# Row sums of four heads at once in 32-column tiles, and the inverse spread from PSUM

## What was changed

The row sums of a step's two pairs are made in one go, one step later: four matmuls with 32 columns of ones, each into 32 partitions of `bank_d`. The inverse is made once a step for all four heads. ScalarE copies the whole bank into two inverse tiles in SBUF, in which half of the partitions hold their own head, and VectorE copies four blocks of 32 partitions from PSUM over the other half. The two products with the raw output then run in place in SBUF. `psum` has room for four heads, and the inverse lies in its second half. The output projection's first part moves from unit 6 to unit 7 and the following ones by one unit, and unit 6 of even g isn't held any more. The maxima move to partitions 96 to 127, so that their tiles fit beside other data, and the output at the very end projects the earlier pairs ahead of the last row sums.

```diff
+    MAX_ROW = 96
...
-    cos, sin, ident, ones = kept.cos, kept.sin, kept.ident, sb("ones", [P, HD])
+    cos, sin, ident, ones = kept.cos, kept.sin, kept.ident, sb("ones", [P, 32])
...
-    psum = sb("psum", [P, 2, L])
-    outs = sb("outs", [P, 4, L])
-    rden, o_raw, o = outs[:, 0], outs[:, 1], outs[:, 2:4]
+    psum = sb("psum", [P, G, L])
+    inverse, o = psum[:, 2:4], sb("o", [P, 3, L])
+    rden = inverse[:, 0]
+    TILE = (0, 64, 32, 96)
+    MOVED = ((0, 0, 32), (0, 64, 96), (1, 32, 0), (1, 96, 64))
...
-    HELD = ((2, 3, 6, 7), (1, 2, 4, 5), (2, 3, 6, 7), (1, 2, 5))
+    HELD = ((2, 3, 7), (1, 2, 4, 5), (2, 3, 7), (1, 2, 5))
...
-        def output_lo(r, half, slot):
+        def output_lo(r, raw, slot):
             pool.wait_ge(oh_done, r + 1)
-            pool.tensor_tensor(ol[:, slot], o[:, half], oh[:, slot].bitcast(F32), ALU.subtract).then_inc(ol_done, 1)
+            pool.tensor_tensor(ol[:, slot], o[:, raw], oh[:, slot].bitcast(F32), ALU.subtract).then_inc(ol_done, 1)
 
         def add_weights(s, u):
 
             n, kt, r = UNITS * s + u, u % TT, 2 * s + u // TT
+            sums = psum[:, 0:2] if u < TT else psum[:, 2:4]
             if kt == 1:
                 pool.wait_ge(exp_done, n + 1)
-                if past(r, 1):
-                    pool.wait_ge(den_mm, r)
-                pool.tensor_tensor(psum[:], p[:, 0], p[:, 1], ALU.add).then_inc(psum_done, 1)
+                if isinstance(s, int) and s == 0 and u == 1:
+                    pool.wait_ge(w_lo, 1)
+                if past(s, 1):
+                    if u < TT:
+                        pool.wait_ge(den_mm, s)
+                    else:
+                        pool.wait_ge(o_done, 2 * s)
+                pool.tensor_tensor(sums, p[:, 0], p[:, 1], ALU.add).then_inc(psum_done, 1)
             elif kt > 1:
                 pool.wait_ge(exp_done, n + 1)
                 pool.wait_ge(psum_done, 3 * r + kt - 1)
-                pool.tensor_tensor(psum[:], psum[:], p[:, kt], ALU.add).then_inc(psum_done, 1)
+                pool.tensor_tensor(sums, sums, p[:, kt], ALU.add).then_inc(psum_done, 1)
...
+        def place_inverse(s):
+
+            act.wait_ge(newton_done, s + 1)
+            for half in range(2):
+                act.activation(inverse[:, half], bank_d[:], ACT.Copy).then_inc(placed_done, 1)
...
                     if u == 0 and (past(b, 1) or g > 0):
-                        output_raw(2 * s - 1)
+                        output_raw(s - 1, g - 1, 1)
+                    if u == 1 and (past(b, 1) or g > 0):
+                        invert(s - 1)
...
-                    if u == 2 and (past(b, 1) or g > 0):
-                        invert(2 * s - 1)
-                    if u == (3 if g == 2 else 2) and (past(b, 1) or g > 0):
-                        output_hi(2 * s - 2, 0, (2 * g - 2) % OT, *before)
...
-                    if u == 4 and (past(b, 1) or g > 0):
-                        output_hi(2 * s - 1, 1, (2 * g - 1) % OT, *before)
+                    if u == 2 and (past(b, 1) or g > 0):
+                        place_inverse(s - 1)
+                    if u == 5 and (past(b, 1) or g > 0):
+                        for half in (1, 0):
+                            output_hi(2 * s - 1 - half, raw_slot(g - 1, half), (2 * g - 2 + half) % OT, *before)
                     if u == 4:
-                        output_raw(2 * s)
-                    if u == 6:
-                        invert(2 * s)
+                        output_raw(s, g, 0)
...
-        def normalize(r, half):
-
-            dve.wait_ge(rden_done, r + 1)
-            dve.tensor_tensor(bank_d[:], bank_d[:], rden[:], ALU.mult).then_inc(first_done, 1)
-            dve.wait_ge(first_done, r + 1)
-            dve.scalar_tensor_tensor(out=bank_d[:], in0=bank_d[:], scalar=-2.0, in1=rden[:], op0=ALU.add,
+        def newton(s):
+
+            dve.wait_ge(rden_done, s + 1)
+            dve.tensor_tensor(bank_d[:], bank_d[:], rden, ALU.mult).then_inc(first_done, 1)
+            dve.wait_ge(first_done, s + 1)
+            dve.scalar_tensor_tensor(out=bank_d[:], in0=bank_d[:], scalar=-2.0, in1=rden, op0=ALU.add,
                                      op1=ALU.mult).then_inc(newton_done, 1)
-            dve.wait_ge(newton_done, r + 1)
-            dve.wait_ge(raw_done, r + 1)
-            if past(r, 2):
-                dve.wait_ge(ol_done, r - 1)
-            dve.scalar_tensor_tensor(out=o[:, half], in0=bank_d[:], scalar=-1.0, in1=o_raw[:], op0=ALU.mult,
-                                     op1=ALU.mult).then_inc(o_done, 1)
+
+        def spread(s):
+
+            dve.wait_ge(placed_done, 2 * (s + 1))
+            for half, src, at in MOVED:
+                dve.tensor_copy(inverse[at:at + 32, half], bank_d[src:src + 32, :]).then_inc(moved_done, 1)
+
+        def normalize(s, g):
+
+            dve.wait_ge(moved_done, 4 * (s + 1))
+            for half in (1, 0):
+                raw = o[:, raw_slot(g, half)]
+                dve.wait_ge(raw_done, 2 * s + half + 1)
+                dve.scalar_tensor_tensor(out=raw, in0=inverse[:, half], scalar=-1.0, in1=raw, op0=ALU.mult,
+                                         op1=ALU.mult).then_inc(o_done, 1)
...
-                    if g % 2 == 1 and u < 3:
-                        add_part(g, u + 1)
+                    if g % 2 == 1 and u < TT:
+                        add_part(g, u)
                     n = u - (1 if g == 2 else 0)
                     if n in (0, 1) and rotates(b, g):
                         sum_queries(s + 2, n)
-                    if u in (0, 2) and g == 2 and not is_last(b):
-                        sum_keys(b + 1, u // 2)
+                    if u in (0, 5) and g == 2 and not is_last(b):
+                        sum_keys(b + 1, u // 5)
                     if u in (3, 4) and g == 1 and not is_last(b):
                         turn_keys(b + 1, u - 3)
+                    if u == 2 and (past(b, 1) or g > 0):
+                        newton(s - 1)
                     if u == 3 and (past(b, 1) or g > 0):
-                        normalize(2 * s - 1, 1)
+                        spread(s - 1)
+                    if u == 4 and (past(b, 1) or g > 0):
+                        normalize(s - 1, g - 1)
                     n = u - (5 if g == 1 else 4)
                     if n in (0, 1) and projects(b, g):
                         turn_queries(s + 3, b + (g + 3) // KV, (g + 3) % KV, n)
-                    if u == 7 and g % 2 == 0:
-                        add_part(g, 0)
-                    if u == 7:
-                        normalize(2 * s, 0)
 
         batches(dve, body)
-        normalize(2 * STEPS - 1, 1)
+        newton(STEPS - 1)
+        spread(STEPS - 1)
+        normalize(STEPS - 1, KV - 1)
...
-        def row_sums(r, transposed):
-
-            pe.wait_ge(psum_done, 3 * (r + 1))
-            if past(r, 1):
-                pe.wait_ge(o_done, r)
-            if transposed is not None:
-                pe.wait_ge(neg_lo, transposed + 1)
-            for j in range(2):
-                last = pe.matmul(bank_d[j * HD:(j + 1) * HD], ones[:], psum[:, j], start=True, stop=True)
+        def row_sums(s, transposed):
+
+            pe.wait_ge(psum_done, 6 * (s + 1))
+            if past(s, 1):
+                pe.wait_ge(moved_done, 4 * s)
+            if transposed:
+                pe.wait_ge(neg_lo, s + 2)
+            for h in range(G):
+                last = pe.matmul(bank_d[TILE[h]:TILE[h] + 32], ones[:], psum[:, h], start=True, stop=True)
             last.then_inc(den_mm, 1)
...
-                    if g % 2 == 1 and u < 2:
-                        output_part(g, u + 2)
+                    if g % 2 == 1 and u < 3:
+                        output_part(g, u + 1)
...
-                    if u in (6, 7) and g % 2 == 0:
-                        output_part(g, u - 6)
+                    if u == 7 and g % 2 == 0:
+                        output_part(g, 0)
...
-                    if u == odd_sums(g) and g % 2 == 0 and (past(b, 1) or g > 0):
-                        row_sums(2 * s - 1, None)
-                    if u == even_sums(g) and g % 2 == 1:
-                        row_sums(2 * s, s + 1 if nxt or g < KV - 1 else None)
+                    if u == sums_unit(g) and g % 2 == 0 and (past(b, 1) or g > 0):
+                        row_sums(s - 1, True)
                     upto = UNITS * g + u - (0 if (g, u) == (1, 3) and nxt else 1)
...
-                    if u == odd_sums(g) and g % 2 == 1:
-                        row_sums(2 * s - 1, None)
-                    if u == even_sums(g) and g % 2 == 0:
-                        row_sums(2 * s, s + 1)
+                    if u == sums_unit(g) and g % 2 == 1:
+                        row_sums(s - 1, True)
 
         batches(pe, body)
         weighted_values(B - 1, KV - 1, UNITS - 1)
-        row_sums(2 * STEPS - 1, None)
-        last_output()
+        last_output((0, 1))
+        row_sums(STEPS - 1, False)
+        last_output((OT - 1, OT - 2))
```

(126 more changed lines are left out.)

## What the kernel has to compute

```python
q = q * cos + _rotate_half(q) * sin
k = k * cos + _rotate_half(k) * sin
attn = jnp.einsum('bhqd,bhkd->bhqk', q, k) / math.sqrt(HD)
attn = attn + slopes[None, :, None, None] * rel[None, None, :, :]
attn = jax.nn.softmax(attn, axis=-1)
out = jnp.einsum('bhqk,bhkd->bhqd', attn, v)
out = out.transpose(0, 2, 1, 3).reshape(b, l, H * HD)
return out @ Wo
```

## Baseline

| what | before |
|---|---|
| median of 3 runs | 1145.04 us (1143.19 to 1145.13) |
| time of the profiled execution | 1142.94 us |
| its span | 1141.2 us |
| TensorE matmul busy | 1083.3 us, 95% |
| VectorE busy | 833.5 us, 73% |
| GpSimd busy | 744.9 us, 65% |
| ScalarE busy | 557.7 us, 49% |

### Profiler output for the unedited kernel

The page is one execution under the profiler, slowest core; times in us unless marked ns, Lnnn a source line. Parts: engine busy times, 40 slices in busy tenths (PEclk is TensorE's granted clock), DMA queues, the critical chain, the costliest instruction groups (busy, mean ns, idle before and its releaser), DMA issues.

```text
span 1141.2 us, 17895 instructions
## 1 busy us (share of the span) xinstructions
PE 1083.3 (95%) x5456; PEld 716.6 (63%) x5456; DVE 833.5 (73%) x1249; ACT 557.7 (49%) x816; POOL 744.9 (65%) x405
## 2 busy tenths in 40 slices
PE   3889998799999999999999999999999999999997
PEld 3889996545656565656565656565656666566554
DVE  7999985678777776777677776777677777767642
ACT  4746543345454545444544454445444545454553
POOL 3466635367766776677667766676667666867765
PEclk8999998699999999999999999999999999999998
DMA  5533236654445544554455436543654274516400
GB/s 198 187 109 115 89 111 148 139 139 98 98 105 147 116 89 103 147 116 97 98 133 124 107 82 149 121 102 75 156 120 111 56 175 104 126 44 145 101 2 19
DMA packets 86427, 128.37 MB, mean 112 GB/s; under 512 B 27498, under 2 KB 45420, under 8 KB 85872
## 3 DMA queue, kind: packets, MB, share of 16 engines
q1 hardware_dynamic: 86240, 126.81, 45.7%
q10 hardware_dynamic: 144, 1.05, 0.3%
HBM read 22.43 MB, written 16.78 MB: 34 GB/s over the span
## 4 chain that ended last, share of the span: by engine, by line
PE 76%; DVE 4%; issue 2%; DMA 1%; POOL 1%; ACT 0%; SPq 0%; DVEq 0%; POOLq 0%
PE a_bank_o L1346 20%; PE a_bank_s L1332 12%; PE a_bank_m L1307 10%; PE a_bank_s L1333 10%; PE a_bank_f L1270 8%; PE a_bank_f L89 7%; PE a_bank_d L1357 5%; PE a_bank_f L1258 2%; DVE kept_work L1117 1%; DVE a_mx L1140 1%; DVE kept_work L1132 1%; DMA a_q<-kept_qs 1%; POOL a_psum L956 0%; PE a_bank_m L1280 0%; PE a_bank_s L1280 0%
## 5 line engine op out<-in xcount | busy, mean ns | idle before, releaser
L1140 DVE TENSOR_REDUCE a_mx<-a_bank_m 128x2 f32<-128x1024 f32 x251 | 306.3, 1220 | 222.2 <-PE a_bank_m L1307 222.2
L1062 ACT ACTIVATE a_p<-a_bank_s 128x1024 f32<-128x1024 f32 x256 | 262.5, 1025 | 352.0 <-PE a_bank_s L1333 351.3
L956 POOL TENSOR_TENSOR a_psum<-a_psum,a_p 128x1024 f32<-128x1024 f32 x128 | 308.5, 2410 | 28.4 <-ACT a_p L1062 22.7
L952 POOL TENSOR_TENSOR a_psum<-a_p 128x1024 f32<-128x1024 f32 x64 | 157.2, 2456 | 243.3 <-PE a_bank_d L1357 129.9
L1346 PE MATMUL a_bank_o<-a_p,a_v 128*64 128x512 f32 x1024 | 250.7, 605 | 0.1
L1332 PE MATMUL a_bank_s<-a_q,a_k 68*128 68x512 f32 x512 | 219.2, 428 | 2.6 <-DVE a_mx L1140 1.4
L1333 PE MATMUL a_bank_s<-a_q,a_k 128*128 128x512 f32 x512 | 204.2, 399 | 0.0
L1332 PEld LDWEIGHTS a_bank_s<-a_q,a_k 68*128 68x128 f32 x512 | 97.4, 190 | 134.5 <-issue 85.4
L1307 PE MATMUL a_bank_m<-a_k,a_q 66*128 66x512 f32 x502 | 166.4, 413 | 16.0 <-DVE a_mx L1140 14.7
L1346 PEld LDWEIGHTS a_bank_o<-a_p,a_v 128*64 128x64 f32 x1024 | 63.4, 136 | 120.0 <-issue 116.9
L1307 PEld LDWEIGHTS a_bank_m<-a_k,a_q 66*128 66x128 f32 x502 | 91.0, 193 | 48.3 <-DVE a_mx L1140 25.9
(11 more groups left out here) (194 smaller groups left out, 1658.9 us busy)
## 6 DMA issues: line engine op xcount, KB each, us to landing
a_q<-kept_qs SPq DMA_DIRECT2D x128, 256.0 KB, 4.4
kept_work<-kept_qs SPq DMA_DIRECT2D x128, 128.0 KB, 2.3
a_q<-kept_qs SPq DMA_DIRECT2D x128, 128.0 KB, 2.3
a_k<-kept_work SPq DMA_DIRECT2D x96, 128.0 KB, 4.0
kept_xT<-scratch_xt SPq DMA_DIRECT2D x8, 1024.0 KB, 5.1
kept_qs<-in_x SPq DMA_DIRECT2D x8, 512.0 KB, 4.1
scratch_xt<-xTh SPq DMA_DIRECT2D x8, 512.0 KB, 4.5
scratch_xt<-xTl SPq DMA_DIRECT2D x8, 512.0 KB, 5.2
```

Source lines behind the costliest of these rows:

```text
L952: pool.tensor_tensor(psum[:], p[:, 0], p[:, 1], ALU.add).then_inc(psum_done, 1)
L956: pool.tensor_tensor(psum[:], psum[:], p[:, kt], ALU.add).then_inc(psum_done, 1)
L1062: act.activation(p[:, kt], bank_s[:], ACT.Exp).then_inc(exp_done, 1)
L1140: dve.tensor_reduce(mx[:, parity, 2 * i:2 * i + 2], bank[:], axis=AX.X, op=ALU.max).then_inc(max_done, 1)
```

## Timing with the edit

Slower: a run takes 12.7% more time than it did.

The changed kernel takes 1290.12 us (1289.77 to 1290.96) against 1144.3 us for the kernel before in the same comparison, a ratio of 1.127 with a 95% interval of 1.124 to 1.130. It is 146 us slower; I had forecast 15 us faster.

What follows compares the result with a forecast made beforehand. The prediction took TensorE to bound the attention half: 1145 us, less 18 us of TensorE work, plus 3 us for VectorE's delays, gives 1130 us, range 1116 to 1143 us.

Steps and rivals of the forecast that it cites:

- Four 32-column tiles side by side: Row sums on TensorE: four 32-column tiles run at once, about 0.9 us paid once a step, 57 us becomes about 28 us.
- the tiling change: TensorE's matmuls: each change of tiling costs 0.15 to 0.2 us; one more a step, about 5 us over 32 steps.
- The expected gain of some 20 us on TensorE: Cheaper row sums, less extra tiling changes and fewer joined value groups, leave TensorE about 18 us shorter.
- TensorE bounds the kernel, so its saved work is saved time: Attention half: TensorE sets the time, so its 18 us of saved work come off the 1145 us total.
- VectorE: 3 us for its delays: Units 3 and 4: VectorE's copies and products delay the maxima, whose single bank passes delay to TensorE; 3 us allowed.
- Nothing for the end: End of the kernel: no extra time, as a longer inverse chain meets less work on GpSimd.
- The strongest way to slower: Row sums: tiles don't overlap beyond two, still 57 us, plus tiling changes and VectorE's delays, about 1156 us; slower overall 0.12.

## Review

### Why the prediction was wrong

**The main cause.** TensorE was 95% busy and is 87% busy: it waits in three new kinds of places in each batch, and each wait comes from where the change put work in the programs of the other engines. With all three taken away (the output projection reads weight tiles that are always there and stands at its old units, and ScalarE makes no copies) the kernel took 1159.8 us instead of 1290.1 us, so they make 130 of the 146 us.

- The output projection in the last unit of even steps needs the attention output of the step before. The inverse is now made once a step, and from it follow copies, products, rounding and two subtractions on GpSimd, each behind other work. In one batch the last of these, the low part of the output, was ready at 775.0 us and the projection began at 775.07 us. With a projection that waits for nothing the kernel took 1234.8 us, 55 us less.
- The projections moved one unit later run into the query and key projections, which use the same two banks. A bank is freed by an addition that VectorE does behind a maximum. The move alone, made in the kernel before, gave 1184.3 us, 40 us more. In the changed kernel it is 46 us of the 130 by difference, if the three parts add up; no run took it alone out of that kernel.
- ScalarE's copies of the inverse stand ahead of the exponential in its program and wait up to 4.0 us for the Newton step, which VectorE does behind other work. Without them the kernel took 1261.6 us, 29 us less.

The waits themselves are only part of this. After a wait of 3.18 us for an exponential the granted clock was 0.55 over the next 7.5 us, and the same matmuls took 4.45 us at full clock in the kernel that only moves the projections. Over the whole span the same 5456 matmuls kept TensorE busy for 1122 us at a mean granted clock of 0.943 in the changed kernel, and for 1071 us at 0.979 with the three waits away. So some 50 of the 130 us are matmuls that ran longer, and some 80 us are idle time. The changed grouping of the matmuls is in the 50 us too.

**Four 32-column tiles side by side.** The prediction had four such tiles run at once, so that the row sums of a step are paid once and not twice. Right: four heads cost 1.00 us where two cost 1.01 us, and by difference the tiling change 0.14 us. The expected gain of some 20 us on TensorE can be seen as 0.86 us a row sum where no new wait stands in the same unit, but a busy TensorE was no longer what set the time.

**TensorE bounds the kernel, so its saved work is saved time.** This is the step that failed: the sum took the saved matmul time off the total and allowed 3 us for new waits of TensorE, and the three kinds of waits cost 130 us. The step held for the kernel before and was taken over for a kernel in which the order of work on all engines had changed. I priced work and tiling changes, but never walked the new chain, from row sums to the projection that needs them, through the units of each engine.

**VectorE: 3 us for its delays.** The 3 us were for copies and products that delay the maxima. That is too small, and for only one of the routes. I foresaw the single bank of the maxima but not that ScalarE waits for the Newton step, nor that TensorE waits for the accumulator addition. The copies took 0.69 us each (I had 0.6) and the products 0.79 us (I had 1.55), so the work was not underpriced. It came at the wrong moment. With the three waits gone, leaving out VectorE's copies as well gave another 11.9 us, and at 1147.9 us 25 us were still missing to the 1123 us that I then expected from the row sums. By the trace these lie mostly in units 5 to 7, where a rotated query or a maximum stands behind the two products or a moved key sum in VectorE's program; no run moved those.

**Nothing for the end.** The prediction gave the end of the kernel no extra time. From the end of the last row sums to the end of the last addition it took 8.5 us (1129.27 to 1137.73 us) and takes 13.7 us (1271.08 to 1284.80 us), so this term should have been 5 us.

**The strongest way to slower** was named as four tiles that don't overlap, at 1156 us. They overlap; the time went past 1156 us by waits that the prediction did not have.

### What to carry to other kernels

Before you count saved matmul time in a kernel whose engines run fixed programs in step, follow the lengthened chain unit by unit to its first reader, and ask at each engine what stands behind the instruction that will wait. An instruction that waits for another engine must not stand ahead of one whose data is ready, if the busiest engine needs that one next. Moving work by one unit changes which of its neighbours share its buffers: check when the buffer is freed, not only whether the unit has room.

### What was not expected of the hardware

Groups of VectorE in the changed kernel, 350 to 1250 us (busy us, mean ns):

```profile
L1178 DVE COPY a_psum<-a_bank_d 32x512 f32<-32x512 f32 x108 | 74.2, 687 | 3.4
L1131 DVE TENSOR_TENSOR kept_work<-kept_work 128x512 f32<-128x512 f32 x50 | 66.4, 1329 | 0.0
L1186 DVE SCALAR_TENSOR_TENSOR a_o<-a_psum,a_o 128x512 f32<-128x512 f32 x54 | 40.4, 788 | 0.0
```

A copy of 32 partitions from PSUM takes 687 ns, as much as a product over 128 partitions from PSUM, 692 ns in the kernel before. Moving a quarter of the partitions costs VectorE the whole price, four times a step here. And two operations of the same shape with all operands in SBUF took 788 and 1329 ns in the mean. Most of them were shorter: the median of both is 0.68 us, and single ones took up to 1.63 us and 2.70 us. So a mean is a poor price for such an operation, also the 1.55 us that I took for a product. What makes single ones long is not shown by these runs.
